# Stages of the down operands, and the order of the loads and stores around them

### What does this kernel compute?

```python
attn_out = jnp.einsum('btT,bTd->btd', attn, v) @ Wp + bp
cms_out = jax.nn.gelu(attn_out @ cW1 + cb1, approximate=False) @ cW2 + cb2
cms_out = cms_out + target_embed
concat = jnp.concatenate([attn_out, cms_out], axis=-1)
modifier = jax.nn.gelu(concat @ mW1 + mb1, approximate=False) @ mW2 + mb2
out = jnp.clip(x + cms_out + modifier, 0.0, 1.0)
# then three times, for each sequence:
h = gelu(x @ W_down[e] + b_down[e]) @ W_up[e] + b_up[e]
x = layernorm(x + h) * gamma[e] + beta[e]
```

### What does the change do?

The down operands get twelve stages instead of four. In chunks 8 to 11 each of their stores stands in SyncE's order near the place where the operand is made: five in the down phase of the chunk before, nine between the ring's loads. The chunk's first two down weights are issued after the second and fourth ring load, and the pieces of x, y0 and its split form between the loads, the split form over two chunks. The unit columns (the adapters' scales and biases) are loaded in chunks 0 to 2 instead of at the start. The second pair's x is loaded in chunks 12 and 13 and added in chunks 13 and 14, instead of at the end. The adapters' first loads are spread over the last chunk, the first two y0 rows come two and three steps later, and `dg` has six buffers instead of eight.

```diff
-STG = 4
-DG = 8
+STG = 12
+DG = 6
...
-        stage = [at(f"stage{i}", 104 + 2 * i, [P, 2, 2 * P], F32R) for i in range(STG)]
+        stage = [at(f"stage{i}", 88 + 2 * i, [P, 2, 2 * P], F32R) for i in range(STG)]
-        dg = [at(f"dg{i}", k, [P, 2, S], F32R) for i, k in enumerate((160, 164, 168, 144, 148, 152, 112, 116))]
-        xs = [at(f"xs{i}", k, [P, 2, DT, S]) for i, k in enumerate((56, 48))]
-        y0_hl = at("y0_hl", 72, [P, 2, 2, DT, S], F32R)
+        dg = [at(f"dg{i}", k, [P, 2, S], F32R) for i, k in enumerate((144, 148, 160, 164, 152, 168))]
+        xs = at("xs", 56, [P, 2, DT, S])
+        x_late = at("x_late", 112, [P, DT, S])
+        y0_hl = at("y0_hl", 72, [P, 2, DT, S], F32R)
...
-            for u in range(LAYERS * B):
-                unit_columns(u)
...
                 down_weights(4 * ci + 3)
+                if ci < LAYERS:
+                    for b in range(B):
+                        unit_columns(ci * B + b)
...
+            for n in range(LOADED, LOADED + AHEAD):
+                store_operand(n)
+                pieces_after(n)
             for ci in range(NCHUNK, CS):
                 first, ops = aop_at(ci, 0), QC * PROD
-                down_weights(4 * ci)
-                down_weights(4 * ci + 1)
-                for k in range(-STG, ops):
-                    if k >= 0:
-                        load_operand(first + RING + k)
-                    if k + STG < ops:
-                        store_operand(first + STG + k)
-                        pieces_after(first + STG + k)
-                    if ci == NCHUNK and 4 <= k < 8:
-                        x_piece(k - 4)
-                    if ci == NCHUNK + 1 and 0 <= k < 4:
-                        y0_piece(k)
-                    if ci == NCHUNK + 2 and 1 <= k < 9:
-                        y0_split_piece(k - 1)
-                    if k == ops - 3:
+                for k in range(ops):
+                    load_operand(first + RING + k)
+                    if k in (1, 3):
+                        down_weights(4 * ci + k // 2)
+                    if k + 3 >= AHEAD:
+                        store_operand(first + 3 + k)
+                        pieces_after(first + 3 + k)
+                    if k + 3 == ops - 1:
                         down_weights(4 * ci + 2)
+                        break
+                    if ci == NCHUNK and k in (2, 4, 6, 8):
+                        x_piece(k // 2 - 1)
+                    if ci == NCHUNK + 1 and k in (2, 4, 6, 8):
+                        y0_piece(k // 2 - 1)
+                    if ci in (NCHUNK + 2, NCHUNK + 3) and k in (2, 4, 6, 8):
+                        y0_split_piece(4 * (ci - NCHUNK - 2) + k // 2 - 1)
+                for k in range(ops - 3, ops):
+                    load_operand(first + RING + k)
                 down_weights(4 * ci + 3)
+                if ci + 1 < CS:
+                    for n in range(first + ops, first + ops + AHEAD):
+                        store_operand(n)
+                        pieces_after(n)
...
+            def x_late_in(seq):
+
+                if seq == 0:
+                    sp.wait_ge(aop_lo, PREPARED)
+                else:
+                    sp.wait_ge(x_added, 1)
+                sp.dma_start(x_late[:, :, :], xin[2 + seq]).then_inc(s_xlate, 16)
...
             for r in range(PREPARED + RING, TOTAL):
                 load_operand(r)
-                if r in (last_up + RING + 3, last_up + RING + 5):
-                    split_rows(0, (r - last_up - RING - 3) // 2)
-                if r == last_up + RING + 7:
+                if r in (PREPARED + COPS, PREPARED + 2 * COPS):
+                    x_late_in((r - PREPARED) // COPS - 1)
+                at_ = r - last_up - RING
+                if at_ in (3, 6):
+                    split_rows(0, at_ // 3 - 1)
+                if at_ == 9:
                     unit_down(0)
-                if r in (last_up + RING + 13, last_up + RING + 15):
-                    seq = (r - last_up - RING - 13) // 2
-                    sp.wait_ge(aop_used, last_up + LAYER_STEPS[1].index((P3, 0)) + 1)
-                    sp.dma_start(xs[1][:, seq, :, :], xin[2 + seq]).then_inc(s_xs[1], 16)
-                if r == last_up + RING + 16:
+                if at_ == 12:
+                    unit_up(0)
+                if at_ == 15:
+                    split_rows(1, 0)
+                if at_ == 18:
+                    sp.wait_ge(aop_used, last_up + LAYER_STEPS[1].index((P7, 1)) + 1)
                     for b in range(B):
                         sp.dma_start(bup0[:, b, :], bup_all[bass.ds(ex[b], 1)].to_broadcast([P, V])).then_inc(t_bup0, 16)
+            split_rows(1, 1)
             sp.wait_ge(s_spill, 16 * 4)
-            sp.wait_ge(aop_used, dop_at(NCH - 1, 7) + 1)
+            sp.wait_ge(aop_used, dop_at(NCH - 1, 9) + 1)
             sp.dma_start(res[:, 0, :, :], y0_dram[:, 0]).then_inc(s_y0in[0], 16)
-            unit_up(0)
             unit_down(1)
-            for e in range(2):
-                split_rows(1, e)
-            sp.wait_ge(aop_used, dop_at(NCH - 1, 8) + 1)
+            sp.wait_ge(aop_used, dop_at(NCH - 1, 11) + 1)
             sp.wait_ge(f_done, 3)
             sp.dma_start(res[:, 1, :, :], y0_dram[:, 1]).then_inc(s_y0in[1], 16)
...
-                if i == P3 and p == 1:
+                if i == P1 and p == 1:
                     for k in range(STG):
-                        act.wait_ge(s_dst[k], 16 * (PROD * QL // STG))
+                        act.wait_ge(s_dst[k], 16 * len(range(k, PROD * QL, STG)))
...
-                    if ci == NCHUNK + 1 and d < 2 * PAIRS:
-                        first_pair_y0_hi(d // 2, d % 2)
+                    if ci in (NCHUNK + 1, NCHUNK + 2) and d < 2:
+                        first_pair_y0_hi(ci - NCHUNK - 1, d)
...
             def x_add(seq):
 
-                dve.wait_ge(s_xs[1], 32)
+                ci = CS + 1 + seq
+                dve.wait_ge(s_xlate, 16 * (seq + 1))
+                dve.wait_ge(e_done, e_count(ci - 1, 6, 1))
+                nc.vector.tensor_tensor(res[:, 2 + seq, :, :], res[:, 2 + seq, :, :], x_late[:, :, :], ALU.add).then_inc(x_added, 1)
+
+            def second_pair_y0(seq):
                 dve.wait_ge(e_done, e_count(NCH - 1, 6, 1))
                 dve.wait_ge(f_done, 3)
-                nc.vector.tensor_tensor(res[:, 2 + seq, :, :], res[:, 2 + seq, :, :], xs[1][:, seq, :, :], ALU.add).then_inc(x_added, 1)
...
+                        if CS < ci <= CS + 2 and q == 1 and pos == 1:
+                            x_add(ci - CS - 1)
...
                 if s == 0:
-                    x_add(0)
                     second_pair_y0(0)
...
-                    x_add(1)
                     second_pair_y0(1)
```

More of the change, by code:

```diff
@@ L326, in build @@
         d_evac = sem("down_bank_added")
-        s_xs = [sem(f"x_of_pair_landed_{i}") for i in range(PAIRS)]
+        s_xs = sem("x_of_first_pair_landed")
+        s_xlate = sem("x_of_second_pair_landed")
         y0_sum = sem("y0_summed")
@@ L589, in x_piece @@
                     sp.wait_ge(aop_used, used_after(NCHUNK - 1, 1, P6))
-                sp.dma_start(xs[0][:, k // 2, k % 2 * 2:k % 2 * 2 + 2, :], xin[k // 2, :, k % 2 * 2:k % 2 * 2 + 2, :]).then_inc(s_xs[0], 16)
+                sp.dma_start(xs[:, k // 2, k % 2 * 2:k % 2 * 2 + 2, :], xin[k // 2, :, k % 2 * 2:k % 2 * 2 + 2, :]).then_inc(s_xs, 16)
             def y0_piece(k):
@@ L595, in y0_piece @@
                 sp.dma_start(y0_dram[:, k // 2, k % 2 * 2:k % 2 * 2 + 2, :],
-                             xs[0][:, k // 2, k % 2 * 2:k % 2 * 2 + 2, :]).then_inc(s_spill, 16)
+                             xs[:, k // 2, k % 2 * 2:k % 2 * 2 + 2, :]).then_inc(s_spill, 16)
             def y0_split_piece(k):
@@ L601, in y0_split_piece @@
                 sp.wait_ge(y0_lo_done, 2 * b + h + 1)
-                sp.dma_start(y0_split[b, :, e, 2 * h:2 * h + 2, :], f(y0_hl[:, b, e, 2 * h:2 * h + 2, :])).then_inc(s_y0split, 16)
+                sp.dma_start(y0_split[b, :, e, 2 * h:2 * h + 2, :], f(y0_hl[:, e, 2 * h:2 * h + 2, :])).then_inc(s_y0split, 16)
+            for n in range(LOADED, LOADED + AHEAD):
+                store_operand(n)
+                pieces_after(n)
             for ci in range(NCHUNK, CS):
                 first, ops = aop_at(ci, 0), QC * PROD
-                down_weights(4 * ci)
@@ L622, in _ @@
+                for k in range(ops - 3, ops):
+                    load_operand(first + RING + k)
                 down_weights(4 * ci + 3)
+                if ci + 1 < CS:
+                    for n in range(first + ops, first + ops + AHEAD):
+                        store_operand(n)
+                        pieces_after(n)
             def split_rows(b, e):
-                sp.wait_ge(aop_used, aop_at(NCH - 1, 1) + 2 + 2 * b)
+                sp.wait_ge(aop_used, aop_at(NCH - 1, 1) + LAYER_STEPS[1].index((P5, 0)) + 1)
@@ L1209, in first_pair_y0_hi @@
                 act.wait_ge(y0_done, 2 * seq + h + 1)
```

(26 more changed lines are left out.)

### What did one profiled run look like?

One profiled execution on the slowest core, in us unless ns is written; L12 is line 12 of the kernel. 1 busy time (PEld: TensorE's weight loads), 2 busy tenths in 40 slices (PEclk: granted clock), 3 DMA queues, 4 the chain that ended last, 5 costly groups with the idle time before them and its releaser, 6 DMA issues.

```text
span 1235.4 us, 15542 instructions
## 1 busy us (share of the span) xinstructions
PE 1185.1 (96%) x5280; PEld 972.4 (79%) x5280; DVE 761.7 (62%) x1351; ACT 531.2 (43%) x964; POOL 162.6 (13%) x146
## 2 busy tenths in 40 slices
PE   9999999999999999999978887999999999899997
PEld 7788878788887888888857666888888887678886
DVE  5344485866669665655546465665644546778785
ACT  5334353663454434343424434333131313148786
POOL 0332230000000000000000000000000000268981
PEclk9999999999999999999989889999999999899999
DMA  5765453356554454645965829626767769935654
GB/s 191 267 213 175 162 176 124 128 181 237 188 205 176 165 205 136 221 135 216 375 247 196 323 72 354 239 73 192 195 194 193 193 196 333 350 143 174 229 176 171
DMA packets 112437, 250.73 MB, mean 203 GB/s; under 512 B 13268, under 2 KB 13268, under 8 KB 108518
## 3 DMA queue, kind: packets, MB, share of 16 engines
q1 hardware_dynamic: 112358, 249.73, 59.2%
HBM read 154.25 MB, written 95.43 MB: 202 GB/s over the span
## 4 chain that ended last, share of the span: by engine, by line
PE 77%; DMA 9%; DVE 7%; SPq 2%; ACT 2%; issue 2%; POOL 1%; POOLq 0%; DVEq 0%; ACTq 0%
PE psum L710 75%; DMA down_operands<-stage 4%; DMA prep<-wdu_dram 2%; PE psum L970 2%; DMA ring<-down_operands 1%; DMA experts<-experts_dram 1%; DVE g_hl L1521 1%; POOL prep L1851 1%; DMA res<-y_spill 1%; DVE c_op L1561 1%; DVE a_op L1376 0%; SPq L481 0%; ACT prep L1010 0%; PE psum L744 0%; DVE xs L1568 0%
## 5 line engine op out<-in xcount | busy, mean ns | idle before, releaser
L710 PE MATMUL psum<-a_op,ring 128*128 128x512 f32 x1344 | 322.8, 393 | 15.0 <-DMA ring<-up_operands 7.8
L710 PEld LDWEIGHTS psum<-a_op,ring 128*128 128x128 f32 x1344 | 253.1, 189 | 73.5 <-issue 10.7
L710 PE MATMUL psum<-g_hl,w_hl 128*128 128x512 f32 x1152 | 270.8, 396 | 13.0 <-DVE g_hl L1521 12.6
L710 PEld LDWEIGHTS psum<-g_hl,w_hl 128*128 128x128 f32 x1152 | 220.1, 192 | 61.4 <-DVE g_hl L1521 13.8
L710 PE MATMUL psum<-c_op,ring 128*128 128x512 f32 x672 | 163.3, 390 | 0.4 <-DVE c_op L1561 0.3
L710 PEld LDWEIGHTS psum<-c_op,ring 128*128 128x128 f32 x672 | 125.8, 188 | 27.8 <-DVE c_op L1561 1.8
L1125 ACT ACTIVATE g<-g,sm 128x512 f32<-128x512 f32 x96 | 69.5, 724 | 127.6 <-DVE g L1501 60.6
L1521 DVE TENSOR_TENSOR g_hl<-g,g_hl 128x512 fp32r<-128x512 f32 x96 | 66.1, 688 | 49.5 <-ACT g_hl L1148 48.4
L710 PE MATMUL psum<-dg,ring 128*128 128x512 f32 x336 | 80.1, 400 | 5.8 <-DMA ring<-down_operands 5.8
L1857 POOL MEMSET acc_u<- 128x1024 f32 x1 | 1.0, 955 | 632.2 <-DVE w_hl L1514 632.2
L1105 ACT CAST ring<-asum 128x256 fp32r<-128x256 f32 x96 | 38.5, 404 | 104.1 <-PE psum L710 76.0
(11 more groups left out here) (149 smaller groups left out, 1586.0 us busy)
## 6 DMA issues: line engine op xcount, KB each, us to landing
up_operands<-ring SPq DMA_DIRECT2D x168, 256.0 KB, 2.6
ring<-up_operands SPq DMA_DIRECT2D x168, 256.0 KB, 3.1
wdu_split<-prep SPq DMA_DIRECT2D x36, 512.0 KB, 2.9
down_operands<-stage SPq DMA_DIRECT2D x56, 256.0 KB, 5.4
ring<-down_operands SPq DMA_DIRECT2D x56, 256.0 KB, 3.0
rawp<-up_w_dram SPq DMA_DIRECT2D x24, 512.0 KB, 4.7
wraw<-dn_w_dram SPq DMA_DIRECT2D x48, 256.0 KB, 3.2
wd<-wdu_split SPq DMA_DIRECT2D x12, 1024.0 KB, 8.7
```

Source lines behind the costliest of these rows:

```text
L710: ins = nc.tensor.matmul(ps, lw(el), rw(er), start=first and i == 0, stop=last and i == 2, skip_group_check=skip)
```

### How fast was the old version?

| | |
|---|---|
| time, median of 3 runs | 1235.52 us (1234.52 to 1237.47) |
| the profiled execution: its own time | 1237.19 us |
| its span in the trace | 1235.4 us |
| TensorE matmuls | 1185.1 us busy (96%), 5280 |
| VectorE | 761.7 us (62%) |
| ScalarE | 531.2 us (43%) |
| GpSimd | 162.6 us (13%) |
| bytes moved by DMA | 250.73 MB, 203 GB/s at the mean |

### What happened to the run time?

The edit saved 2.4% of the run time.

The changed kernel takes 1206.49 us (median of 4 runs, 1204.36 to 1209.39) against 1236.49 us, the median of the 4 runs of the kernel before: 30.0 us less, a ratio of 0.9755 with a 95% interval of 0.9718 to 0.9792. The profiled execution took 1204.43 us, its span 1202.7 us. On the page, TensorE's busy time fell from 1185.1 to 1172.8 us, as its matmuls run slow less often; the other 20 us are idle time that went.

A forecast was written before the change was run, and what follows sets the result against it. TensorE was taken to bound the kernel, held up where the change acts. 1235.5 less 33 us in the middle and 5 at the end gave 1197.5, predicted as 1198 us, between 1184 and 1216.

The forecast's parts named there:

- That chunks 7 to 11 lose some 39 us: From 599.97 to 762.20 us, three down and up phase pairs take 162.23 us instead of 123.3: 38.9 us lost.
- that the stages cause nearly all of it: Nearly all 38.9 us: with four stages, an operand waits until the store four ahead lands, 5.4 us at the median.
- That late issue of the stores was part of it: In SyncE's order, stores are issued behind weights and ring loads, adding to the operands' wait; no size of its own.
- That 33 us would be won in these chunks: Twelve stages with early stores gain 33 us; DMA backlog leaves 1 to 2 us of stall in each of four up phases.
- That the unit columns are worth nothing: Loading the unit columns later than at the start: nothing counted.
- That the end gives 5 us: At the end, spreading the adapters' loads and adding x earlier, less the later first y0 rows: 5 us net.
- 7.8 us lost behind the late ring load: At the end, 30 matmuls took 9.99 us behind a 4.63 us ring wait, where 6.8 would do.
- The way to slower: Denser stores delay ring loads in up phases and at the end: waits cost some 45 us, 1242 us; slower 0.04.

### Why was the prediction right on the cause, and 8.5 us off?

The main cause, shown: with four stage buffers, ScalarE could not make a down operand until the store four ahead of it had landed, and stood there 76.1 us in all; the operands of the current down phase came late behind it in program order, and TensorE stood idle. Twelve buffers alone, put into the kernel before, took 23.1 us off it (1237.24 to 1214.19 us). Four buffers in the otherwise changed kernel gave 22.1 of its 30.0 us back (1228.55 us).

- **That chunks 7 to 11 lose some 39 us: right; that the stages cause nearly all of it: right in the main.** From chunk 7's down phase to chunk 11's the kernel before took 203.16 us, where phases that nothing holds would take 163.7, so that 39.4 us were lost (the forecast's 38.9 took 19.34 us, the length of a modelled run, for an up phase; starts give 19.17 us). The changed kernel takes 179.60 us. But of the 26.6 us that TensorE stood idle there before, 7.2 us were waits on the ring's loads already, which more stages don't take away. The line of its waits from 600 to 762 us (us in total, times, longest):

```profile
PE psum L710 <- DMA ring<-up_operands: 7.2, 6, 1.9
```

  A long wait there was paid twice, as the matmuls behind it ran slow. Two lines of the windows (bounds, length, busy times and counts of five engines, granted clock, DMA share, GB/s), the first of the kernel before around its wait for g_hl, the second of the changed kernel over an up phase with four short waits:

```profile
619.00:632.00 13.00, 7.11 (x22) 5.57 (x22) 7.21 (x14) 1.96 (x5) 0.00 (x0) 0.74 0.32 122
```

```profile
616.00:640.00 24.00, 20.57 (x88) 15.82 (x87) 14.11 (x29) 10.73 (x21) 0.00 (x0) 1.00 0.89 319
```

  The mean granted clock around that wait was 0.74, part of the stretch at 1.2 and part at 2.4 GHz, and 12 matmuls behind the wait took 5.18 us, where a row of 12 takes 3.00 us at full clock. Waits of at most 1.5 us, as in the changed kernel's up phases, left the clock at 1.00.

- **That late issue of the stores was part of it: not borne out, without harm to the sum.** Twelve stages with the old order of issue took 1206.42 us, the same as the changed kernel. ScalarE waits for no store in either order.

- **That 33 us would be won in these chunks: too much by 9.4 us, the mis-sized term.** The forecast let 1 to 2 us of stall stay in each of four up phases; 4.37, 4.52, 4.29 and 2.67 us stayed. The forecast named the place rightly, ring loads that come late behind other transfers. It set the time in which a load lands against the ring's lead, the 6.8 us from a buffer coming free to the use of its next content. How late SyncE issues the load it put at nothing, and that was most of the loss. An up phase is 14 operations of six matmuls, each with one operand from the ring. In chunk 8's the 10th, 11th, 12th and 14th operand came late. The 14th comes with the phase's eighth load, whose buffer is free after eight operations of 1.36 us, at 626.96 us. SyncE issued it at 629.95 us, 2.99 us late, and its matmuls started at 638.16 us, 8.21 us behind the issue, 1.41 us more than the lead: 4.40 us together. Rows of SyncE there (start, length of the issue, what):

```profile
620.35 0.32 SPq L536 DMA_DIRECT2D ring<-up_operands  x1
...
623.46 1.38 SPq L525 DMA_DIRECT2D down_operands<-stage  x1
...
629.95 0.39 SPq L536 DMA_DIRECT2D ring<-up_operands  x1
```

  Between 622.19 and 630 us SyncE goes from one issue to the next almost without a gap, through stores, pieces of x, a raw weight and the ring's loads, and single issues last up to 1.38 us. The eighth load was 2.99, 4.32, 3.82 and 3.49 us late in the four phases, 14.6 us, where 15.9 us were lost. With the same bytes moved behind the urgent loads or into the down phases, it went out 0.19 us after its buffer came free (629.27 us in chunk 8) in all four, the up phases took 19.04 us, and the kernel took 1194.52 us:

```profile
629.46 0.38 SPq L536 DMA_DIRECT2D ring<-up_operands  x1
```

  This is the DMA view of the changed kernel over one up phase (issues, KB each, median us to landing):

```profile
GB/s 287 160 75 7 137 253 58 195 410 273 140 154 386 399 403 417 225 212 253 256 318 372 403 410 413 437 410 389 406 410 396 451 413 389 393 403 413 417 444 393
...
ring<-up_operands SPq DMA_DIRECT2D x14, 256.0 KB, 7.8
```

  The ring's loads need 7.8 us at the median in it. The engines moved 389 to 451 GB/s in the last 18 of these 40 slices of 0.6 us, above the 375 that the forecast took for the top. The Trainium skill, "Perfetto Trace Analysis", section "Roofline", puts a core that is alone on its memory at about 435 GB/s, the sum of its 16 DMA engines; the trace agrees with it at the mean: the 18 slices come to 411, though three of them stand above it (437, 451 and 444). Shown is that what stands ahead of the ring's loads makes the rest of the loss, and that bytes have a part in it: with half of every store left out, in as many transfers, the losses fell from 15.9 to 9.9 us and the lateness of the eighth loads from 14.6 to 11.8 us. How much of the rest is bytes in flight and how much the number of issues, no run separates.

- **That the unit columns are worth nothing: wrong, by 5.5 us.** Put back at the start they made the changed kernel 1212.03 us, and up to chunk 7's down phase it took 600.23 us instead of 594.32. Nothing was counted because only TensorE's 2.98 us wait on the exponentials was in sight, without what stood ahead of it: SyncE issued twelve small loads for 6.62 us before the first weights of the adapters, which ScalarE splits in its order before the exponentials. The Trainium skill, "DMA: Bandwidth & Descriptors", section "Rules for kernel authors", says that many small transfers are to be put together into one; the trace shows what such loads cost here, 1.7 us at the median to land 5 KB and 6.62 us of SyncE for twelve; no run put them into one.

- **That the end gives 5 us: too much.** The forecast's sum of 7.8 us lost behind the late ring load was right, but the spreading gave back little of it. The traces show 3.5 us (1.65 before the adapters' first transposes, 1.84 behind them); the changed kernel with the old end took 1208.08 us, 1.6 us more by the medians. The late ring load stayed, 3.25 us instead of 4.63, since the DMA engines are full there in either order (391 GB/s over 23 us before, 372 GB/s over 27 us after). When the ring's loads were put first, the first transposes waited 6.79 us for y0 instead, and nothing was won.

- **The way to slower** that the forecast named, ring loads late under denser stores, did happen, but at 15.9 us and not at 45. The point of 1198 us was 8.5 us too low: 9.4 us too much in the middle and 1.5 at the end, against 5.65 us at the start that were not counted, leave 5.3 us by the traces, and the medians fell by 30.0 us where the spans fell by 32.7. For the last 0.5 us, the median of the kernel before came out 1.0 us higher, and the forecast was rounded up by 0.5. So the point owes part of its nearness to luck: had the columns, which it counted at nothing, won nothing, it would have been some 14 us too low.

### What carries over to other kernels?

Look for the buffer whose reuse waits for a transfer to land, and count how many of its kind are made while one is under way; where several engines follow one order, a wait on an unimportant store holds everything behind it. When a stretch of TensorE's time asks for more bytes than the DMA engines move, order the transfers by when they are needed: some 10 us were won here with the same bytes (ratios to the kernel before of 0.9676 against 0.9755) by letting stores and spills wait for the next phase, which had room. For a load that must come in time, count how late its issue goes out behind the others of the same engine, and not only how long it takes to land.

### What did the runs show of the hardware?

- One core moved 411 GB/s of mixed loads and stores at the mean over 10.8 us, and the 256 KB loads that took 3.1 us at the median over the run took 7.8 us at the median in the up phase that holds this stretch.
- Waits of 0.3 to 1.5 us, up to four in an up phase, left the granted clock at 1.00, while in the last down phase 18 matmuls behind 3.25 us of idle took 5.98 us, where the 18 ahead of them had taken 4.37 us (granted clock 0.88 from 1018 to 1032 us).
- Twelve loads of 5 KB took SyncE 6.62 us to issue, 0.55 us each, though the issuing instruction itself lasted 0.33 us at the median, as long as that of a plain 256 KB load (0.32 us): the rest is work on the registers that choose the row, one issue of 0.82 us, and gaps.
- The issue of one 256 KB store by SyncE lasted 1.38 us with other transfers in flight, that of another, 2.7 us before it, 0.42 us.
